# Cross attention in one launch: the bias addition split in two, a batch's last side work moved into the next batch, and another order of PSUM banks

## The diff under test

The ring's order becomes 4, 1, 3, 0, 2; it goes round as before, and what differs is which bank an entry finds where it takes over from batch 0's first three steps. The bias `fc_b` is added to `x_in` in two operations of four batches each, at the end of GpSimd's work for batches 0 and 1, instead of one for all eight behind tile 0 of batch 1. VectorE's low halves of batch 0's last two `Q` entries move from the end of batch 0 into step 0 of batch 1, behind the maxima and reciprocals.

```diff
-    TURN = [4, 1, 2, 3, 0]
+    TURN = [4, 1, 3, 0, 2]
...
+            def add_bias(part):
+                some = slice(0, SETS[0].stop) if part == 0 else slice(SETS[1].start, B)
+                pool.wait_ge(xT_ready, part + 1)
+                pool.wait_ge(x_first_loaded, 16)
+                pool.wait_ge(x_loaded, 16)
+                pool.wait_ge(rows_loaded, 48)
+                pool.tensor_tensor(x_in[:, some, :], x_in[:, some, :],
+                                   rows_in[:, 0:1, :].broadcast_to([Q, some.stop - some.start, P]), ALU.add)\
+                    .then_inc(x_res_ready, 1)
...
-                    if kind == 1 and t == 0:
-
-                        pool.wait_ge(xT_ready, len(SETS))
-                        pool.wait_ge(x_first_loaded, 16)
-                        pool.wait_ge(x_loaded, 16)
-                        pool.wait_ge(rows_loaded, 48)
-                        pool.tensor_tensor(x_in[:, :, :], x_in[:, :, :],
-                                           rows_in[:, 0:1, :].broadcast_to([Q, B, P]), ALU.add).then_inc(x_res_ready, 1)
+                    if kind in (0, 1) and g == NG - 1:
+                        add_bias(kind)
...
-                        if kind == 1:
-                            dve.wait_ge(x_res_ready, 1)
+                        if kind == 1 or b == SETS[1].start + 1:
+                            dve.wait_ge(x_res_ready, 1 if kind == 1 else 2)
                         normalise(src, b - 1, b)
...
-                    step_before(b, t - 1, kind)
+                    step_before(b, t - 1, kind) if t else step_before(b - 1, TILES - 1, kind - 1) if kind == 1 else None
...
-                if first:
-                    step_before(b, TILES - 1, kind)
```

## The program it belongs to

```python
qh = (q @ W_qs).reshape(B, Lq, 16, 64)
kh = (k @ W_ks).reshape(B, Lk, 16, 64)
vh = (v @ W_vs).reshape(B, Lk, 16, 64)
attn = softmax(einsum('bqhd,bkhd->bhqk', qh, kh) / 8)
out = einsum('bhqk,bkhd->bqhd', attn, vh).reshape(B, Lq, 1024)
x = (out @ fc_w + fc_b) + residual            # residual is q, the input x
return (x - mean) * rsqrt(var + 1e-5) * ln_g + ln_b
```

## The kernel as it stood

| | |
|---|---|
| median of 3 runs | 615.47 us (614.75 to 618.16) |
| the profiled execution | 615.2 us, span 613.2 us |
| TensorE matmul busy | 591.5 us, 96% |
| VectorE, ScalarE, GpSimd busy | 479.5, 406.1, 409.8 us |
| TensorE's granted clock, mean | 0.998 of full speed |
| share of the chain that ended last | PE 67%, DVE 20%, ACT 5%, issue 3%, POOL 2% |

### One profiled run, no edit

One profiled execution on the slowest core, in us unless ns is written; L12 is line 12 of the kernel. 1 busy time (PEld: TensorE's weight loads), 2 busy tenths in 40 slices (PEclk: granted clock), 3 DMA queues, 4 the chain that ended last, 5 costly groups with the idle time before them and its releaser, 6 DMA issues.

```text
span 613.2 us, 10890 instructions
## 1 busy us (share of the span) xinstructions
PE 591.5 (96%) x3498; PEld 521.3 (85%) x3498; DVE 479.5 (78%) x1044; ACT 406.1 (66%) x1082; POOL 409.8 (67%) x467
## 2 busy tenths in 40 slices
PE   8989998989999999999999999999999999999997
PEld 8778977978889988898978988798888988889886
DVE  4758986858878788787987688787887778886884
ACT  3757775747767677666776577665776667666771
POOL 5185544697768666796658857497667966597770
PEclk9999999999999999999999999999999999999999
DMA  6123667547636646457734444244343453221241
GB/s 187 38 54 96 147 144 149 139 99 182 145 81 140 167 92 159 81 135 157 135 77 85 112 108 92 60 103 120 88 79 71 87 138 90 65 71 39 65 66 45
DMA packets 152266, 64.19 MB, mean 105 GB/s; under 512 B 135494, under 2 KB 149522, under 8 KB 152210
## 3 DMA queue, kind: packets, MB, share of 16 engines
q1 hardware_dynamic: 151922, 62.51, 45.4%
q10 hardware_dynamic: 288, 0.98, 0.5%
HBM read 27.15 MB, written 11.93 MB: 64 GB/s over the span
## 4 chain that ended last, share of the span: by engine, by line
PE 67%; DVE 20%; ACT 5%; issue 3%; POOL 2%; SPq 1%; DMA 1%; POOLq 0%; ACTq 0%; DVEq 0%
PE tbank L822 11%; PE ring L692 8%; PE pv L900 7%; PE pv L902 7%; PE pv L901 7%; DVE mx L1071 7%; PE ring L693 7%; PE ring L694 7%; DVE wt_lo L1211 6%; PE ring L911 4%; ACT weights L943 2%; ACT wt_hi L1038 2%; DVE wt_hi L1223 1%; PE ring L700 1%; DVE ctxT_lo L1099 1%
## 5 line engine op out<-in xcount | busy, mean ns | idle before, releaser
L1071 DVE TENSOR_REDUCE mx<-ring 128x1 f32<-128x512 f32 (+1 forms) x309 | 192.3, 652 | 70.0 <-PE ring L694 68.8
L943 ACT ACTIVATE weights<-ring,neg_max 128x512 f32<-128x512 f32 (+1 forms) x309 | 200.5, 660 | 50.3 <-DVE neg_max L1075 46.2
L1038 ACT ACTIVATE wt_hi<-tbank 128x512 fp32r<-128x512 f32 (+1 forms) x219 | 126.1, 576 | 129.9 <-PE tbank L822 85.1
L612 POOL COPY joined<-turned 128x768 uint16<-128x768 uint16 x124 | 127.1, 1061 | 57.5 <-DMA turned<-joined 57.1
L1211 DVE TENSOR_TENSOR wt_lo<-tbank,wt_hi 128x512 fp32r<-128x512 f32 (+3 forms) x219 | 131.6, 613 | 26.6 <-ACT wt_hi L1038 26.2
L620 POOL TENSOR_TENSOR wt_lo<-joined,wt_hi 128x384 fp32r<-128x384 f32 x124 | 114.2, 942 | 49.5 <-DVE wt_hi L1223 35.4
L692 PE MATMUL ring<-ctxT_hi,q_hi 128*128 128x512 f32 (+1 forms) x309 | 133.4, 432 | 3.5 <-DVE xT_lo L1087 1.9
L604 POOL COPY joined<-weights 128x768 uint16<-128x768 uint16 x124 | 100.1, 833 | 53.1 <-ACT weights L943 48.1
L822 PEld LDWEIGHTS tbank<-ident,weights 128*128 128x128 f32 (+1 forms) x803 | 94.6, 140 | 42.5 <-issue 18.9
L822 PE MATMUL tbank<-ident,weights 128*128 128x128 f32 (+1 forms) x803 | 124.8, 271 | 5.3 <-DVE wt_lo L1211 4.8
L900 PE MATMUL pv<-wt_hi,ctx_hi 128*128 128x384 f32 (+1 forms) x341 | 124.3, 365 | 3.7 <-DVE attended L1111 2.5
(11 more groups left out here) (133 smaller groups left out, 608.9 us busy)
## 6 DMA issues: line engine op xcount, KB each, us to landing
q_hi<-q_store_hi SPq DMA_DIRECT2D x28, 200.0 KB, 2.5
q_lo<-q_store_lo SPq DMA_DIRECT2D x28, 200.0 KB, 2.8
ctx_in<-in_ctx_dram SPq DMA_DIRECT2D x7, 704.0 KB
recip_rows<-recip_line SPq DMA_DIRECT2D x24, 192.0 KB, 3.5
q_store_hi<-stage SPq DMA_DIRECT2D x16, 200.0 KB, 2.5
q_store_lo<-stage SPq DMA_DIRECT2D x16, 200.0 KB, 3.8
q_store_hi<-stage SPq DMA_DIRECT2D x16, 150.0 KB, 2.8
q_store_lo<-stage SPq DMA_DIRECT2D x16, 150.0 KB, 3.2
```

The lines of the kernel that those rows point to most:

```text
L612: pool.tensor_copy(words.rearrange("p (k h) -> p h k", h=2), source[:, :, :].rearrange("p (h s) r -> p h (s r)", h=2)).then_inc(joined_don ...
L943: done = act.activation(weights[:, t % 2, START[c]:START[c] + WIDTH[c]], src[:, 0:WIDTH[c]], ACT.Exp, bias=neg_max[:, t:t + 1], accum_out= ...
L1038: act.activation(wt_hi[g % 2][:, CS * c:CS * c + CS, at:at + r], tbank[k % TBANKS][:, :, 0:r], ACT.Copy).then_inc(wt_hi_done, 1)
L1071: dve.tensor_reduce(mx[:, t, c:c + 1], src[:, 0:WIDTH[c]], AX.X, ALU.max).then_inc(chunk_max, 1)
```

## On the chip

The kernel now needs 1.2% less time.

The changed kernel takes 608.57 us in the median of 6 runs, the kernel before 615.73 us in the median of its 6; the ratio is 0.9877, 95% interval [0.9854, 0.9899]. One execution of the changed kernel, at a granted clock of 0.656, took 821.85 us and is left out of the ratio and of all that follows; the other five lie between 608.05 and 608.77 us, with a median of 608.40. The forecast was 610.5 us, in a range whose lower end, 608.6, the result misses by 0.03 us. The direction and the three places were right, the sum was too small.

The account below looks back on a forecast made before the run. TensorE was taken to bound the kernel, busy 96% of the span. Gains of 1.4 + 1.3 + 2.3 = 5.0 us off 615.5 us gave a forecast of 610.5 us, range 608.6 to 612.8.

Parts of the forecast that it names:

- The direction: Whole kernel: faster by over 0.5% at chance 0.78, within 0.5% at 0.18, slower at 0.04.
- the three places: TensorE idle at batch 0's step 3, the boundary of batches 0 and 1, and batch 1; 6.31 us idle, 5.0 counted.
- That TensorE bounds the kernel and the change pays only where it stands: Whole kernel: TensorE is busy 96% of the span at full granted clock, so only its standing time can be gained.
- The bank order: Batch 0, step 3: third scores chunk takes bank 3 instead of waiting for bank 2; 1.4 us of 1.94 idle.
- The low halves behind the maxima: Boundary of batches 0 and 1: VectorE scales attended rows first, ending TensorE's 1.57 us wait; 1.3 us counted.
- The bias addition: Batch 1: GpSimd halves tile 3 without first waiting 5.4 us and adding 2.38 us; 2.3 us of 2.80 counted.
- the three terms: Batches 0 and 1: gains of 1.4, 1.3 and 2.3 us, summing to 5.0 us out of 6.31 us idle.
- The way to a slower end: SyncE's queue: low halves some 2 us later delay stores, then GpSimd's joins; end near 617.5 us, slower at chance 0.04.

## Afterwards

### Why the prediction was right in its causes and too small in its sum

The main cause of the measured gain is that four stalls of TensorE in batches 0 and 1 are gone, all but 0.33 us of the first, and that everything behind them starts earlier by their whole length. Matmul by matmul, TensorE is 1.61 us earlier from step 3 of batch 0 on, 1.66 us more from the batch boundary on, and 1.36 and 1.91 us more from the two places in batch 1 on: 6.5 us, of a lead of 6.8 at the end and a measured difference of 7.2 us (615.73 to 608.57). About half a microsecond of the rest is stretches at half clock that the kernel before has in some executions (below).

**That TensorE bounds the kernel and the change pays only where it stands: right.** Not one matmul was added or taken away, and the lead moves nowhere but at the four stalls and, by 0.17 us, at the start.

**The bank order, forecast 1.4 us: right, a little small.** With the new order alone TensorE led by 1.55 us at this place and the kernel took 613.94 us for 615.27 in executions without a stretch at half clock. The third chunk of scores waited for bank 2, which a transpose of x held until VectorE had taken its low half; it now takes bank 3, which ScalarE has read before, and still waits 0.33 us for that read.

**The low halves behind the maxima, forecast 1.3 us: right in kind, too small.** Moved alone, they brought 1.9 us (613.41 us for 615.27). VectorE had stood in front of work that TensorE was waiting for, because an unrelated low half was waiting for a DMA. ScalarE still waits 1.68 us for that DMA, and TensorE no longer for what stands behind it.

**The bias addition, forecast 2.3 us: the largest term and the worst sized.** Split and moved alone it brought 3.4 us in time (611.84 us for 615.27) and 3.2 us in the trace. GpSimd had waited 5.4 us for a transpose of x that only the second half of the addition needs, with the halving of tile 3 behind it in its stream. Half the addition put back without that wait brought neither stall of batch 1 back. With the wait, the second came back at 1.69 us of idle time and the first did not, 2.1 us lost for the 3.3 of the kernel before. So the wait is what makes GpSimd late enough to matter, and the adding behind it lengthens the loss almost one for one. What the wait costs by itself was not run.

**The step that failed: the sizes of the three terms, which sum to 5.0 us.** Of 1.94, 1.57 and 2.80 us of idle time, 6.31 together, the prediction counted 1.4, 1.3 and 2.3. TensorE got back 1.61, 1.66 and 3.27 us, 6.5 together. Two things were wrong. First, the terms were marked down from the idle time. The largest, GpSimd's, lost 0.5 us with no reason given, and it has the largest miss, 1.0 us. The other two were marked down because later work of VectorE and a ring bank held longer might take part of the gain away. In the trace of the changed kernel neither did: between the places no more than 0.1 us of a lead is lost. The three parts alone gain 1.3, 1.9 and 3.4 us, 6.6 together, for 6.9 of the whole. (Only the third of a microsecond that is left of the first stall was rightly taken off.) Second, the printed idle time of the other three stalls, 4.37 us, was itself too low. The idle time printed before a matmul counts from the modelled end of the last one, but matmuls overlap, and the next would have started before that end. At the boundary the last matmul before the stall started at 99.54 us and the next at 101.45, 1.91 us later; in a running sequence starts are 0.20 us apart, so 1.71 us were lost. The row printed 1.57, and 1.66 came back. The two matmuls, in the timeline of the kernel before:

```profile
99.54 0.35 PE L694 MATMUL ring<-ctxT_hi,q_lo 128*128 128x420 f32 x1
101.45 0.45 PE L900 MATMUL pv<-wt_hi,ctx_hi 128*128 128x448 f32 x1 [1.57 <-DVE attended L1111]
```

For the two places in batch 1 the same count gives 1.29 and 1.83 us for a printed 1.13 and 1.67; 1.36 and 1.91 came back. Counted so, the forecast would have been 609.0 us: 615.5 less 1.71, 1.29, 1.83 and, for the first place, the 1.67 us by which bank 3 was free earlier, which makes 6.5.

**A part not foreseen: half clock behind a stall.** With the stall at the boundary in place, some executions also have a stretch at half clock (1.2 GHz) in their middle. Of the kernels that have this stall (the kernel before, the bank order alone, the bias addition alone, the whole change without the low halves), 27 of the 63 executions whose clock is on record have a mean granted clock of 0.997 or less; of those without it, 0 of 23. (The one execution of the changed kernel at 0.656, which took 821.85 us, is not counted and not explained.) That the stall brings the low clock about is argued from this and from the two traces in which the clock falls 1.0 to 1.5 us after TensorE starts again; no run shows why the stalls left in the other kernels never did so. In the profiled execution of the changed kernel without the move of the low halves, the stretch cost TensorE 1.6 us; that execution took 611.49 us for 610.38 to 610.51 of the others. So the medians of the kernel before stand a little above what its stalls alone would make them (615.73 and 616.09, against 615.27 in executions at full clock), and this gives the change about half a microsecond more in the median, an estimate from these numbers.

**The way to a slower end, where later stores of the query halves hold back GpSimd's joins: did not happen.** The low halves of both entries were ready at 100.02 us for 100.74 before. Set against TensorE, that is 1.1 us later by its lead of 1.8 us ahead of the boundary, and 2.7 us later by its lead of 3.4 behind it, so the delay came about as forecast. But the first join came at 102.29 us for 105.08, 2.8 us earlier, and no TensorE wait followed.

### What to carry to other kernels

Price a stall of the bounding engine by the starts of the instructions on both sides of it, less the usual distance of starts, and not by the idle time printed behind a modelled end; and discount it only if you can name an engine that will be late all the same, because it waits for something that does not move. Look in each in-order stream for an operation that waits long for something that only part of it needs, or that nobody wants yet, with wanted work behind it: split it, or put it where its input has long been there. One short stall can cost twice, since the clock may fall behind it; the spread between executions tells of that before the mean does.

### What the runs showed of the hardware that was not expected

The granted clock can fall after a stall of under 2 us of TensorE, and it does so in some executions only. In the profiled run of the bias addition alone, with a stall of 1.95 us at 36.8 us and one of 1.86 us at 102.0 us, it fell behind both, 1.5 and 1.2 us after TensorE had started again, and stayed at the 1.2 GHz level for 3.41 us each time. This is the TensorE timeline behind the second:

```profile
102.02 0.44 PE L906 MATMUL pv<-wt_hi,ctx_hi 128*128 128x448 f32 x1 [1.86 <-DVE attended L1117]
...
102.71 0.37 PE L906 MATMUL pv<-wt_hi,ctx_hi 128*128 128x448 f32 x1
...
103.40 0.57 PE L906 MATMUL pv<-wt_hi,ctx_hi 128*128 128x448 f32 x1
...
104.52 0.57 PE L906 MATMUL pv<-wt_hi,ctx_hi 128*128 128x448 f32 x1
```

Starts at half clock are 0.37 us apart for 0.20 at full. In the run of the bank order alone, a stall of the same 1.86 us was followed by a granted clock of 1.00. Which of the two happens is not explained by these runs, and length alone does not tell. All ten executions of the kernel with the low halves moved alone had a clock of 0.998 or 0.999, with stalls of 1.95 us in batch 0 and of 1.13 and 1.69 us in batch 1, and none at the boundary. The Trainium skill, page "TensorE: Matmul & The Clock Gate", Part 1, says that the throttled state is the default and activity releases it; the rows above agree that missing activity brings it back.

The full clock is granted at a different moment of each execution, 4.1 to 6.9 us after the start of the span in the eight profiled ones, though the first matmul starts at 1.12 us in all of them. By matmul 30 their TensorE is up to 1.4 us apart. Leads of TensorE between two traces have to be read from one place to the next, not from the start.

Small operations of VectorE that read two SBUF tensors can be held up by GpSimd: the 36x128 subtraction has a median of 0.29 us and took 2.09 in the run with half the addition at its old place and no wait. It started at 116.31 us during GpSimd's copies, which ended at 117.28, and ended at 118.40 during the subtractions that followed them. In the eight traces it ran 55 times with no GpSimd operation beside it and took 0.29 us each time. Each of the 120 (of all 248) that took 0.30 us or more had a GpSimd copy or subtraction beside it, and but for the one of 2.09 us none took over 0.96. Another 73 had one beside them and took no longer than the 55. The page "SBUF — State Buffer" of the Trainium skill, section "Who interferes with whom", says that such an instruction contends with a GpSimd instruction that reads SBUF; the trace agrees, with the 2.09 us beside the median of 0.29.
